# First stage of a Flamingo block rebuilt: key path first, loads and evacuations in another order, zero products ahead, normalisation on GpSimd

### What does this kernel compute?

```python
x = x + jnp.tanh(g_xattn[0]) * _L0_xattn_ref(_layernorm(x, axis=-1), ctx_768, Wq, Wk, Wv, Wout, bout)
x = x + jnp.tanh(g_ffn[0]) * _L0_ffn_ref(_layernorm(x, axis=-1), Wr, W1, W3, W2)
x = x + jnp.tanh(g_xattn[1]) * _L1_xattn_ref(_layernorm(x, axis=-1), ctx_768, Wq, Wk, Wv, Wo, bo)
x = x + jnp.tanh(g_ffn[1]) * _L1_ffn_ref(_layernorm(x, axis=-1), ...)
# x (8,128,128), ctx_768 (8,77,96) f32; in _L0_xattn_ref: 8 heads of 128, all batches attend to all 616 keys
# sim = (x Wq)(ctx Wk)^T * 1.5 * 128**-0.5 per head; softmax; (attn (ctx Wv)) Wout + bout
...
```

### Which lines change?

Jobs run in the order WQ, WK, CTX, QK, WV, four keys, VO, XN, four keys, five values. Wq and Wk are the first loads of the two load queues; Wv and the four small broadcast loads move from ScalarE's queue to SyncE's. ScalarE runs one Tanh on constants after its loads. TensorE multiplies 16 tiles of zeros (bf16, 512 columns) before it waits for the first load. The normalisation of x and the split of Wout run on GpSimd; the statistics stay on VectorE, behind the jobs WQ and WK; ScalarE's copy of Wout comes before the third key. The semaphores of the stage are cleared by GpSimd at the head of the second stage. The arithmetic of the result is unchanged.

```diff
--- before.py
+++ after.py
@@ -84,7 +84,7 @@
 
 
     def __init__(self, nc, stack):
-        self.nc, self.stack = nc, stack
+        self.nc, self.stack, self.sems = nc, stack, []
 
     def scope(self, stack):
         return Core(self.nc, stack)
@@ -96,7 +96,8 @@
         return Split(self.sb(name + "_hi", shape, F32R)[:], self.sb(name + "_lo", shape, F32R)[:])
 
     def sem(self, name):
-        return self.stack.enter_context(self.nc.semaphore(name))
+        self.sems.append(self.stack.enter_context(self.nc.semaphore(name)))
+        return self.sems[-1]
 
 
 def wait(eng, sem, value):
@@ -168,17 +169,21 @@
         var_eps = c.sb("ln_var0", [P, TT])
         rstd = c.sb("ln_rstd0", [P, TT])
         gates_raw = c.sb("gates_raw", [P, 4])
+        warm = c.sb("warm", [P, F], BF16)
+        table = c.sb("table", [P, TT])
 
         loaded = {n: c.sem("a_ld_" + n) for n in ("x", "ctx", "wq", "wk", "wv", "wout", "small")}
-        ident_done, zero_done = c.sem("a_ident"), c.sem("a_zero")
+        ident_done, zero_done, warm_done = c.sem("a_ident"), c.sem("a_zero"), c.sem("a_warm")
         var_done, rstd_done, xn_done = c.sem("a_var"), c.sem("a_rstd"), c.sem("a_xn")
         pe_done, hi_done, lo_done = c.sem("a_pe"), c.sem("a_hi"), c.sem("a_lo")
         wout_hi, wout_lo = c.sem("a_wouthi"), c.sem("a_woutlo")
 
-        CTX, WQ, WK, WV, QK, VO, XN = range(7)
-        K0 = 7
-        V0 = K0 + H0
+        WQ, WK, CTX, QK, WV = range(5)
+        KEY = [5, 6, 7, 8, 11, 12, 13, 14]
+        VO, XN = 9, 10
+        V0 = 15
         JOBS = V0 + KT
+        WARM = 16
 
         def slot(j):
             return g.psum[:, 2 * (j % 4):2 * (j % 4) + 2, :].rearrange("p b n -> p (b n)")
@@ -191,7 +196,7 @@
             if j == WQ:
                 return ps.rearrange("p (h n) -> p h n", n=P), wqT, 1.0
             if j in (WK, WV):
-                return ps.rearrange("p (h n) -> p h n", n=P)[:, :, 0:C], (wkT, wvT)[j - WK], 1.0
+                return ps.rearrange("p (h n) -> p h n", n=P)[:, :, 0:C], wkT if j == WK else wvT, 1.0
             if j == QK:
                 return ps[0:C, :].rearrange("p (h n) -> p h n", n=P), qk, SCALE0
             if j == VO:
@@ -200,7 +205,7 @@
                 return ps, g.xnT, 1.0
             if j < V0:
                 half = ps.rearrange("p (b n) -> p b n", b=2)[:, :, 0:KEYS // 2]
-                return half, g.keys0[:, j - K0, :].view("p (b n) -> p b n", b=2), 1.0
+                return half, g.keys0[:, KEY.index(j), :].view("p (b n) -> p b n", b=2), 1.0
             kt = j - V0
             rows = P if kt < KT - 1 else KLAST
             return ps[0:rows, :], g.values0[0:rows, kt, :], 1.0
@@ -209,28 +214,31 @@
 
         @block.sync
         def _(sp):
+            sp.dma_start(wq[:], io["L0_xattn_Wq"]).then_inc(loaded["wq"], 16)
             sp.dma_start(ctx_rows[:, 0:KT - 1, :],
                          io["ctx"][0:(KT - 1) * P, :].rearrange("(t p) c -> p t c", p=P)).then_inc(loaded["ctx"], 16)
             sp.dma_start(ctx_rows[0:KLAST, KT - 1, :], io["ctx"][(KT - 1) * P:KEYS, :]).then_inc(loaded["ctx"], 16)
-            sp.dma_start(wq[:], io["L0_xattn_Wq"]).then_inc(loaded["wq"], 16)
-            sp.dma_start(wk[:], io["L0_xattn_Wk"]).then_inc(loaded["wk"], 16)
-
-            sp.wait_ge(zero_done, 1)
+            sp.dma_start(wv[:], io["L0_xattn_Wv"]).then_inc(loaded["wv"], 16)
+            sp.dma_start(g.bias0[:], io["L0_xattn_bout"].partition_broadcast(P)).then_inc(loaded["small"], 16)
+            sp.dma_start(g.bias1[:], io["L1_xattn_bo"].partition_broadcast(P)).then_inc(loaded["small"], 16)
+            sp.dma_start(gates_raw[:, 0:2], io["g_xattn"].partition_broadcast(P)).then_inc(loaded["small"], 16)
+            sp.dma_start(gates_raw[:, 2:4], io["g_ffn"].partition_broadcast(P)).then_inc(loaded["small"], 16)
+
+            sp.wait_ge(zero_done, 2)
             for e in range(E):
                 sp.dma_start(g.expert_in[e * CAP:(e + 1) * CAP, :].rearrange("(p r) d -> p (r d)", r=4),
                              g.zeros[0:CAP // 4, :]).then_inc(g.expert_in_zeroed, 16)
 
         @block.scalar
         def _(act):
+            act.dma_start(wk[:], io["L0_xattn_Wk"]).then_inc(loaded["wk"], 16)
             act.dma_start(g.x[:], io["x"].rearrange("(t p) d -> p t d", p=P)).then_inc(loaded["x"], 16)
-            act.dma_start(wv[:], io["L0_xattn_Wv"]).then_inc(loaded["wv"], 16)
             act.dma_start(wout[:], io["L0_xattn_Wout"].rearrange("(h p) d -> p h d", p=P)).then_inc(loaded["wout"], 16)
-            act.dma_start(g.bias0[:], io["L0_xattn_bout"].partition_broadcast(P)).then_inc(loaded["small"], 16)
-            act.dma_start(g.bias1[:], io["L1_xattn_bo"].partition_broadcast(P)).then_inc(loaded["small"], 16)
-            act.dma_start(gates_raw[:, 0:2], io["g_xattn"].partition_broadcast(P)).then_inc(loaded["small"], 16)
-            act.dma_start(gates_raw[:, 2:4], io["g_ffn"].partition_broadcast(P)).then_inc(loaded["small"], 16)
+
+            act.wait_ge(zero_done, 2)
+            act.activation(table[:], g.minus_half[:], ACT.Tanh)
             for j in range(JOBS):
-                if j == QK:
+                if j == KEY[2]:
                     act.wait_ge(loaded["wout"], 16)
                     act.copy(wout_s.hi, wout[:]).then_inc(wout_hi, 1)
                 ps, to, factor = evacuation(j)
@@ -245,25 +253,27 @@
             step(pool.memset(g.ident[:], 0.0))
             step(pool.affine_select(out=g.ident[:], in_=g.ident[:], compare_op=ALU.not_equal, fill=1.0,
                                     base=0, pattern=[[-1, P]], channel_multiplier=1))
+            pool.memset(g.minus_half[:], -0.5).then_inc(zero_done, 1)
             pool.memset(g.zeros[:], 0.0).then_inc(zero_done, 1)
-            pool.memset(g.minus_half[:], -0.5).then_inc(zero_done, 1)
             pool.wait_ge(zero_done, 2)
             pool.wait_ge(var_done, 1)
             pool.tensor_tensor(rstd[:], var_eps[:], g.minus_half[:], ALU.pow).then_inc(rstd_done, 1)
+            pool.wait_ge(rstd_done, 1)
+            for t in range(TT):
+                pool.tensor_scalar(xn[:, t, :], g.x[:, t, :], moments[:, t, 0:1], rstd[:, t:t + 1],
+                                   ALU.subtract, ALU.mult).then_inc(xn_done, 1)
+            pool.wait_ge(wout_hi, 1)
+            pool.tensor_tensor(wout_s.lo, wout[:], f32(wout_s.hi), ALU.subtract).then_inc(wout_lo, 1)
 
         @block.vector
         def _(dve):
             step = Chain(dve, g.dve_steps)
-            dve.wait_ge(loaded["x"], 16)
-            layernorm_stats(dve, step, g.x, stats, moments)
-            layernorm_variance(dve, moments, var_eps).then_inc(var_done, 1)
+            dve.memset(warm[:], 0.0).then_inc(warm_done, 1)
             for j in range(JOBS):
-                if j == WV:
-                    dve.wait_ge(rstd_done, 1)
-                    layernorm_apply(dve, g.x, moments, rstd, xn, xn_done)
-                if j == QK:
-                    dve.wait_ge(wout_hi, 1)
-                    dve.tensor_tensor(wout_s.lo, wout[:], f32(wout_s.hi), ALU.subtract).then_inc(wout_lo, 1)
+                if j == CTX:
+                    dve.wait_ge(loaded["x"], 16)
+                    layernorm_stats(dve, step, g.x, stats, moments)
+                    layernorm_variance(dve, moments, var_eps).then_inc(var_done, 1)
                 ps, to, factor = evacuation(j)
                 dve.wait_ge(hi_done, j + 1)
                 if factor == 1.0:
@@ -274,6 +284,9 @@
 
         @block.tensor
         def _(pe):
+            pe.wait_ge(warm_done, 1)
+            for _ in range(WARM):
+                pe.matmul(g.psum[:, 7, :], warm[:, 0:P], warm[:], start=True, stop=True)
             pe.wait_ge(ident_done, 2)
             for j in range(JOBS):
                 ps = slot(j)
@@ -285,8 +298,8 @@
                         last = pe.transpose(ps[0:C, kt * P:kt * P + rows], ctx_rows[0:rows, kt, :],
                                             g.ident[0:rows, 0:rows])
                 elif j in (WQ, WK, WV):
-                    pe.wait_ge(loaded[("wq", "wk", "wv")[j - WQ]], 16)
-                    w, rows = ((wq, D), (wk, C), (wv, C))[j - WQ]
+                    name, w, rows = {WQ: ("wq", wq, D), WK: ("wk", wk, C), WV: ("wv", wv, C)}[j]
+                    pe.wait_ge(loaded[name], 16)
                     for h in range(H0):
                         last = pe.transpose(ps[:, h * P:h * P + rows], w[:, h * DH0:(h + 1) * DH0],
                                             g.ident[0:rows, 0:rows])
@@ -305,9 +318,10 @@
                         last = pe.transpose(ps[:, t * P:(t + 1) * P], xn[:, t, :], g.ident[:])
                 elif j < V0:
                     pe.wait_ge(lo_done, QK + 1)
+                    h = KEY.index(j)
                     for b in range(2):
                         n = KEYS // 2
-                        last = matmul3(pe, ps[:, b * BANK:b * BANK + n], qk[:, j - K0, :],
```

(4 more changed lines are left out.)

### What did one profiled run look like?

The page is one execution under the profiler, slowest core; times in us unless marked ns, Lnnn a source line. Parts: engine busy times, 40 slices in busy tenths (PEclk is TensorE's granted clock), DMA queues, the critical chain, the costliest instruction groups (busy, mean ns, idle before and its releaser), DMA issues. The chain is left out here.

```text
span 589.5 us, 9904 instructions
## 1 busy us (share of the span) xinstructions
PE 512.6 (87%) x3050; PEld 453.4 (77%) x3050; DVE 407.6 (69%) x803; ACT 321.4 (55%) x690; POOL 251.8 (43%) x218
## 2 busy tenths in 40 slices
PE   3989999999999698579998474899858999999996
PEld 3968999999999587578885243789846768888885
DVE  3677887788887773458882422899556687777776
ACT  2456676666666332467663253566426465756652
POOL 1005565554654327046535620677422054444320
PEclk9999999999999766579998685699758999999999
DMA  9002000000000401134514375223000422221101
GB/s 260 14 20 72 1 1 3 1 0 0 0 0 0 143 10 53 32 105 148 159 45 133 112 224 161 78 82 99 1 1 0 128 90 90 89 68 51 62 34 36
DMA packets 48773, 38.43 MB, mean 65 GB/s; under 512 B 4069, under 2 KB 41509, under 8 KB 48741
## 3 DMA queue, kind: packets, MB, share of 16 engines
q1 hardware_dynamic: 42157, 33.06, 18.6%
q10 hardware_dynamic: 5560, 2.89, 1.9%
q0 software_dynamic: 1024, 2.10, 1.2%
HBM read 28.76 MB, written 9.27 MB: 65 GB/s over the span
## 5 line engine op out<-in xcount | busy, mean ns | idle before, releaser
L406 POOL TENSOR_TENSOR sb_weights<-sb_weights,sb_rden 128x616 f32<-128x616 f32 x64 | 77.7, 1214 | 67.1 <-DVE sb_rden L507 67.1
L1717 DVE TENSOR_TENSOR sb_fhidden<-sb_fsilu,ps_all 128x512 f32<-128x512 f32 x64 | 43.9, 685 | 32.4 <-ACT sb_fsilu L1647 29.4
L1525 POOL TENSOR_TENSOR sb_fws_lo<-sb_expert_w,sb_fws_hi 128x512 fp32r<-128x512 f32 x22 | 33.9, 1540 | 67.4 <-ACT sb_fws_hi L1522 66.7
L494 DVE TENSOR_REDUCE sb_neg_max<-ps_all 128x1 f32<-128x616 f32 x64 | 51.1, 799 | 12.1 <-PE ps_all L80 11.6
L1647 ACT ACTIVATE sb_fsilu<-ps_all 128x512 f32<-128x512 f32 x64 | 38.1, 597 | 34.5 <-PE ps_all L80 34.0
L78 PE MATMUL ps_all<-sb_xn2T_hi,sb_fws_hi 128*128 128x512 f32 x128 | 52.0, 406 | 3.7 <-DVE sb_fhidden L1717 3.7
L1704 DVE TENSOR_TENSOR sb_fhid_lo<-sb_fhidden,sb_fhid_hi 128x512 fp32r<-128x512 f32 x64 | 53.9, 842 | 0.8 <-ACT sb_fhid_hi L1635 0.7
L482 ACT ACTIVATE sb_weights<-ps_all,sb_neg_max 128x616 f32<-128x616 f32 x64 | 50.5, 788 | 6.0 <-DVE sb_neg_max L494 6.0
L80 PE MATMUL ps_all<-sb_xn2T_hi,sb_fws_lo 128*128 128x512 f32 x128 | 50.7, 396 | 0.0
L79 PE MATMUL ps_all<-sb_xn2T_lo,sb_fws_hi 128*128 128x512 f32 x128 | 50.6, 395 | 0.0
L1635 ACT CAST sb_fhid_hi<-sb_fhidden 128x512 fp32r<-128x512 f32 x64 | 39.5, 617 | 14.4 <-DVE sb_fhidden L1717 14.4
(11 more groups left out here) (297 smaller groups left out, 1657.2 us busy)
## 6 DMA issues: line engine op xcount, KB each, us to landing
sb_expert_w<-in_L_ffn_W_dram SPq DMA_DIRECT2D x24, 256.0 KB, 3.2
values<-sb_vstage SPq DMA_DIRECT2D x16, 308.0 KB
sb_vraw<-values SPq DMA_DIRECT2D x8, 576.0 KB, 4.3
sb_spread<-mix SPq DMA_DIRECT2D x8, 512.0 KB, 4.3
sb_expert_w<-in_L_ffn_w_gate_dram SPq DMA_DIRECT2D x8, 256.0 KB, 4.2
sb_expert_w<-in_L_ffn_w_up_dram SPq DMA_DIRECT2D x8, 256.0 KB, 4.6
sb_expert_w<-in_L_ffn_w_down_dram SPq DMA_DIRECT2D x8, 256.0 KB, 5.2
expert_in<-sb_zeros SPq DMA_DIRECT2D x8, 160.0 KB, 8.9
```

Source lines behind the costliest of these rows:

```text
L406: pool.tensor_tensor(w, w, rden[:, u % 4:u % 4 + 1].to_broadcast([P, KEYS]), ALU.mult).then_inc(norm_done, 1)
L494: dve.tensor_reduce(neg_max[:, s % 2:s % 2 + 1], scores(s), AX.XY, ALU.max, negate=True).then_inc(max_done, 1)
L1717: dve.tensor_tensor(hidden[u % 2][:], silu[u % 2][:], up_bank(u, 1), ALU.mult).then_inc(mult_done, 1)
```

### How long did it take before?

| | |
|---|---|
| median of 3 runs | 575.08 us (573.12 to 580.49) |
| profiled execution, span | 589.5 us |
| its own mean granted TensorE clock | 0.896 |
| PE busy over the span | 512.6 us (87%) |
| DVE, ACT, POOL busy | 407.6, 321.4, 251.8 us |
| first stage: last instruction starts, first product of the second stage | 40.55 us, 42.09 us |

### Faster or slower?

The kernel needs nearly the same time, 0.43% more.

The changed kernel takes 576.23 us (571.79 to 583.04, 20 runs) against 573.88 us for the kernel before (20 runs of its own, with the first three among them). The ratio is 1.0043, 95% interval 1.0024 to 1.0062: slower by 2.4 us where 571.6 was forecast. The medians are of all runs, and every ratio in this document is of the fast runs alone, those within 1.5% of the fastest run of their kernel.

A forecast was written before the change was run, and what follows sets the result against it. It took the first stage's serial chain, 41.8 of about 575 us, as what counts; 4 us gained at the head, part given back at VO, left about 3.5: 575.1 - 3.5 = 571.6 us, range 567.0 to 576.0.

The forecast's parts named there:

- The head: First stage's start: Wq near 7 us rather than 10, QK at about 11.3, 4 us gained; first key near 16.5.
- The wait of VO for the split: First stage: Wout's split on GpSimd follows the normalisation, so VO waits until about 22.5 with TensorE idle some 2 us.
- the way to a slower kernel: GpSimd done at 25 us, VO, XN, second keys wholly at slower speed, stage end 44, 577.5 us; over 2% slower 0.03.
- term 1: Start of VO in the first stage: about 22.5 us, after Wout's split of about 2.6 us on GpSimd.
- term 2: First stage's sum: VO, XN, four keys end near 31, values 7 us, tail 2.4; end near 38.5, about 3.5 earlier.
- the work from VO to the last key: First stage on TensorE: VO, XN and four keys end near 31 us, against 32.3 before, or earlier where speed holds.
- The base: Kernel before: first stage a serial chain of 41.8 us of about 575; QK from 15.3 to 19.4, VO about as long.
- The zeros: TensorE at the head: may keep the faster speed through the weight transposes; at most 1 us for QK itself.

### Why was the prediction wrong?

**The main cause.** TensorE waits for the remainder of Wout (what its rounding leaves), which the change put on GpSimd behind the normalisation, and without which VO, the 24 products of Wv and Wout, can't start. In the changed kernel the split ran from 22.17 to 24.51 us, TensorE stood still for 2.76 us, and VO then ran at the lower clock (granted 0.50, 1.2 GHz) in 3.85 us. With Wout rounded before the first key and split on VectorE, and all else as changed, VO started at 22.28 us, took 1.90 us at a granted clock of 1.00 (2.4 GHz), and the stage ended at 38.36 instead of 43.21 us. Of these 4.85 us, the earlier start of VO is 2.4, its speed 1.9 (24.65 to 28.52 against 22.28 to 24.29), and the transposes and keys up to the first value the last 0.6. The time fell from 1.0043 to 0.9989 of the kernel before, some 3 us and clear of noise. That the lower speed of VO comes of the wait is not shown: with the rounding early and the split still on GpSimd, TensorE waited for 0.63 us only, and VO ran at 0.50 as the four keys before it had. And in two traces of the kernel before, VO took 3.8 us where it waited for nothing and 2.05 where it waited for 1.82 us.

**Two delays that hide each other.** The split needs GpSimd free and Wout rounded. GpSimd's eight normalisations took 6.25 us and ended at 22.2, and ScalarE's rounding, put before the third key, ended at 21.7 us. With the rounding moved early alone, the stage ended at 43.27 us; with the normalisation moved to VectorE alone, at 42.99 (one trace each). Only with the rounding early and the split off GpSimd did the stage end earlier, at 38.36. Undoing one of the two alone would have cleared it of blame.

**What held.** The head was read well: Wq near 7 us (7.37 measured), QK at about 11.3 (11.65), the first key near 16.5 (16.61). The table load left the chain. The wait of VO for the split was named too, and so was the way to a slower kernel: the split done at 25 us, VO and the second four keys wholly at the lower speed, the stage ending at 44, the time 577.5. Most of that happened (24.51, 43.21 and 576.23 us; the second four keys ran at a mean of 0.94). But the forecast did not go by it, and its 577.5 lay above the forecast's own upper bound of 576.0.

**What failed, term by term.** The forecast had the stage end at 38.5 us, and it ended at 43.21. Of the 4.7 us between, 2.15 are the start of VO (term 1), 1.9 a slip in adding up (term 2), and 0.6 the work from VO to the last key, which took 9.1 us where 8.5 were forecast.

1. The split was said to end, and VO to start, at about 22.5 us; it was 24.65. The split itself was sized from a row of half its width and came out right (2.34 us against 2.6). What stands ahead of it was priced too low. The normalisation had no term of its own: VectorE's row was at hand (2.13 us for eight), and GpSimd took 6.25, nearly three times as long. And the rounding, which 22.5 less 2.6 puts at about 19.9 us, ended at 21.7, so that even without the normalisation on GpSimd VO began at 24.26.
2. The sum did not follow from its own terms. It had VO, the transposes and the keys end near 31 us, then 7 us of values and 2.4 us of tail, and called the end 38.5. That is 40.4, a gain of 1.4 us against 41.8, not 3.5. The values and tail measured 9.45 us (33.76 to 43.21), as assumed. By its own terms the forecast would have been about 573.7 us, still a gain.
3. The base was one trace, in which QK and VO took 3.8 us each at the lower speed. In a second trace of the same kernel they took 2.0 us each, and the first stage ended at 40.54 instead of 41.77, so there may be less to gain at the head than the first trace shows. The faster QK alone did not bring VO forward there: it began at 19.75 us against 19.39, after a wait of 1.82 us for the remainder of Wout. So the wait that the change made longer was close by in the kernel before. The long span of the first trace (589.5 us) is no sign of this: with the clearing of semaphores added, which leaves the first stage as it was, a trace of 571.9 us had QK and VO at 3.8 and 3.9 us. Nor is a span as such longer than a timed run: the changed kernel's, 575.4 us, is of an execution that was timed at 577.26. The time that the gain was taken from, 575.1 us from three runs, was 573.88 with twenty.
4. The zeros were granted up to 1 us. Without them QK ran just as fast (2.04 us) and started 0.3 us earlier: the transposes of Wq began at 6.18 us, against 7.37 behind the zeros in the changed kernel. In time no difference is resolved: 1.0066 (1.0034 to 1.0097) of the kernel before without them, 1.0043 (1.0024 to 1.0062) with them.

**How the times add up.** Where the second stage ends, the kernel before stands at 195.5 and 195.3 us, 194.7 with the clearing of semaphores alone; the changed kernel at 197.0. That is 1.5 to 2.3 us of the measured 2.4 (interval 1.4 to 3.6). The rest of the kernel took 394.0 us in the first of these traces, 376.9 and 377.2 in the other two and 378.4 in the changed one; four variants of the change took 377.3 to 378.7, so a cost there is not shown. The clearing itself measured 0.9985 (0.996 to 1.0009), no cost. What stays open is whether the change without its wait is a gain: with Wout rounded early and split on VectorE, the one trace stands 2.1 to 2.9 us ahead of the three at the end of the second stage, and the time at 0.9989 (0.9951 to 1.0027). Nor did any run put the old order of jobs beside the new one with all else alike.

The Trainium skill bears on the first term: its page "GPSIMD Engine Reference", section "4.1 Engine selection", advises VectorE for elementwise work and calls GpSimd about twice as slow with two inputs and roughly line-rate with one. The two-input split agrees (2.34 us on GpSimd in the changed kernel, 1.24 where it was moved to VectorE). The normalisation, one tensor and two values for each partition, does not: 0.78 us for each tile on GpSimd against 0.34 on VectorE, as the rows below show, so the measurement decides.

Operations that write the normalised x (median of the durations in ns between the slashes), in the kernel before and in the changed one:

```profile
L146 DVE TENSOR_SCALAR sb_xn_first<-sb_x,sb_ln_moments,sb_ln_rstd x8: 337/341/344, 15.1 to 16.9; 128x128 f32<-128x128 f32 x8
```

```profile
L263 POOL TENSOR_SCALAR sb_xn_first<-sb_x,sb_ln_moments,sb_ln_rstd x8: 782/783/802, 15.9 to 21.4; 128x128 f32<-128x128 f32 x8
```

### What carries over to other kernels?

Before work goes to an idle engine, price all that stands ahead of it in that engine's order, and ask when the first consumer wants it: here the normalisation had 6 us to spare, and the 2.3 us behind it had none. When two producers release one wait at nearly the same time, take both away in one experiment, or neither will seem to matter. And add up the terms again before the total goes down; take the base from more than one trace, since the same stage ended at 40.54 us in one and at 41.77 in another.

### What did the runs show of the hardware that was not expected?

- The same 24 products ran at either speed from one execution to the next of the same kernel: QK in the kernel before took 3.76 us in one trace and 1.99 in another, both behind the same transposes, and 3.78 in a trace of that kernel with the clearing of semaphores added. The granted clock reads 1.00 in both stretches, so at the head of a trace the duration of the products says more than that column.
- Eight operations on VectorE pass in 2.13 us though each lasts 0.34 (they overlap, 0.26 apart); on GpSimd each lasts 0.78 and they follow one another in 6.25.
